# VectorE makes W1's low part ahead of ELU in the first two half-heads

### Which function is being tuned?

```python
def gat_layer(x, W, a_s, a_d, b, edge_index, concat):
    h = (x @ W).reshape(n, H, C)
    ...
    e = jax.nn.leaky_relu(alpha_s[src] + alpha_d[dst], NEG_SLOPE)
    m = jax.ops.segment_max(e, dst, num_segments=n)
    e = jnp.exp(e - m[dst])
    denom = jax.ops.segment_sum(e, dst, num_segments=n)
    alpha = e / (denom[dst] + EPS)
    out = jax.ops.segment_sum(h[src] * alpha[:, :, None], dst, num_segments=n)
    ...
h = gat_layer(x, W1, a_src1, a_dst1, b1, edge_index, concat=True)   # 8 heads
h = jax.nn.elu(h)
out = gat_layer(h, W2, a_src2, a_dst2, b2, edge_index, concat=True) # 1 head
```

### What was edited?

In half-heads 0 and 1, in a step that also works on the next half-head's weights, the W1 tile's low part is issued right behind the weights' low part, ahead of the exponent's terms, ELU, the exponent and h's low part. It was issued behind h's low part. The other half-heads keep their order.

```diff
@@ -1052,6 +1052,8 @@
                         w1_low(dve, at, j, w1_at[t])
                     if low is not None and not (first and low == NT - 1):
                         weights_low(dve, at, j + 1, low, par)
+                    if t in w1_at and s is not None and u in (0, 1):
+                        w1_low(dve, at, j, w1_at[t])
                     if t == sum_at and not first:
                         sum_low(dve, at, j + 1, par)
                     if s is not None and not first:
@@ -1064,7 +1066,7 @@
                         z_low(dve, at, j, k)
                     if 0 <= i < KT:
                         h_low(dve, at, j, i)
-                    if t in w1_at and s is not None:
+                    if t in w1_at and s is not None and u not in (0, 1):
                         w1_low(dve, at, j, w1_at[t])
                     if s is not None:
                         weights(dve, at, j + 1, s, tv)
```

### What did one profiled run look like?

The page is one execution under the profiler, slowest core; times in us unless marked ns, Lnnn a source line. Parts: engine busy times, 40 slices in busy tenths (PEclk is TensorE's granted clock), DMA queues, the critical chain, the costliest instruction groups (busy, mean ns, idle before and its releaser), DMA issues.

```text
span 1746.3 us, 23672 instructions
## 1 busy us (share of the span) xinstructions
PE 1714.1 (98%) x8766; PEld 903.8 (52%) x8766; DVE 1398.0 (80%) x2457; ACT 877.9 (50%) x1288; POOL 2.4 (0%) x12
## 2 busy tenths in 40 slices
PE   8999999899999999999999999999999999999999
PEld 3444444444454544545454544545454544579659
DVE  8989669888888888888878888888888877678821
ACT  5989665735363544535354544545353443458220
POOL 0000000000000000000000000000000000000000
PEclk9999999999999999999999999999999999999999
DMA  7444651322141313233133413223141314401001
GB/s 265 146 145 135 258 218 44 109 70 70 64 103 49 115 25 109 55 103 73 61 94 94 115 30 104 55 79 73 61 108 44 103 39 140 148 1 40 19 28 64
DMA packets 133747, 159.60 MB, mean 91 GB/s; under 512 B 21704, under 2 KB 98040, under 8 KB 132992
## 3 DMA queue, kind: packets, MB, share of 16 engines
q1 hardware_dynamic: 131504, 151.79, 28.7%
q10 hardware_dynamic: 2128, 6.29, 0.9%
HBM read 151.15 MB, written 6.91 MB: 91 GB/s over the span
## 4 chain that ended last, share of the span: by engine, by line
PE 87%; DVE 6%; ACT 4%; DMA 1%; issue 1%; ACTq 0%; SPq 0%; DVEq 0%
PE ps L1975 27%; PE ps L2008 20%; PE ps L1995 20%; PE ps L1864 9%; PE ps L2152 4%; PE ps L2160 3%; PE ps L1920 2%; DMA xt<-in_x_dram 1%; PE ps L1844 1%; PE ps L2096 1%; DVE ta L1182 1%; ACT tb L1729 1%; DVE junk_m L734 1%; ACT ta L1730 0%; ACT xh L1487 0%
## 5 line engine op out<-in xcount | busy, mean ns | idle before, releaser
L1975 PE MATMUL ps<-p_high,xh 128*128 128x512 f16 x720 | 273.7, 380 | 0.0
L1975 PE MATMUL ps<-p_low,xh 128*128 128x512 f16 x720 | 273.6, 380 | 0.0
L1975 PE MATMUL ps<-p_high,xl 128*128 128x512 f16 x720 | 273.5, 380 | 0.0
L1864 PE MATMUL ps<-dst_hot,src_hot 128*128 128x512 f16 x1024 | 224.9, 382 | 9.5 <-DVE dst_hot L759 8.6
L1995 PE MATMUL ps<-z_high,w_high 128*128 128x512 f16 x576 | 218.3, 379 | 7.8 <-DVE w_low L932 5.9
L1995 PE MATMUL ps<-z_high,w_low 128*128 128x512 f16 x576 | 218.3, 379 | 0.0
L1995 PE MATMUL ps<-z_low,w_high 128*128 128x512 f16 x576 | 218.3, 379 | 0.0
L1574 ACT ACTIVATE z_high<-work 128x512 f16<-128x512 f32 x96 | 60.6, 632 | 229.2 <-DVE work L924 229.2
L1864 PEld LDWEIGHTS ps<-dst_hot,src_hot 128*128 128x128 f16 x1024 | 100.0, 98 | 134.1 <-DVE src_hot L757 10.2
L1561 ACT ACTIVATE p_high<-tb 128x512 f16<-128x512 f32 x126 | 79.5, 631 | 143.5 <-DVE tb L888 143.5
L2008 PE MATMUL ps<-w_high,h_high 128*128 128x512 f16 x760 | 139.0, 326 | 0.9 <-DVE w_low L937 0.9
(11 more groups left out here) (266 smaller groups left out, 2886.0 us busy)
## 6 DMA issues: line engine op xcount, KB each, us to landing
w_raw<-in_L_gnn_W_dram SPq DMA_DIRECT2D x192, 384.0 KB, 3.6
wv<-in_L_gnn_W_dram SPq DMA_DIRECT2D x48, 384.0 KB, 3.8
work<-in_L_gnn_W_dram SPq DMA_DIRECT2D x12, 768.0 KB, 6.6
wv<-in_L_gnn_W_dram SPq DMA_DIRECT2D x12, 768.0 KB, 6.2
as_row<-logit_rows SPq DMA_DIRECT2D x16, 512.0 KB, 5.3
ab_rows<-ab_dram SPq DMA_DIRECT2D x15, 512.0 KB, 4.1
arow<-in_L_gnn_a_src_dram SPq DMA_DIRECT2D x8, 384.0 KB, 4.9
arow<-in_L_gnn_a_dst_dram SPq DMA_DIRECT2D x8, 384.0 KB, 6.2
```

The costliest lines, as they stand in the source:

```text
L1864: mm = pe.matmul(ps[:, b, :], src_hot[:, c % RING, b * P:(b + 1) * P], dst_hot[:, c % RING, :], start=(j == 0), stop=(j == CG - 1))
L1975: mm = pe.matmul(bank[(k + 1) % 2], a[:, s, kk], b[j][:, s, :], start=(s == 0 and n == 0), stop=(s == NT - 1 and n == 2))
```

### What were the times without the change?

| | us |
|---|---|
| median of 3 runs (1748.45 to 1752.27) | 1748.65 |
| the profiled execution's own time | 1748.07 |
| its span | 1746.3 |
| TensorE busy in the span (98%) | 1714.1 |
| VectorE busy (80%) | 1398.0 |
| ScalarE busy (50%) | 877.9 |
| TensorE at L1995 waiting for L932 (W1's low part), 3 times | 5.9 |

### Faster or slower?

About level: a run takes 0.14% less time than it did.

Over 22 runs of each kernel the median fell from 1750.74 us (1747.97 to 1754.25) to 1748.46 us (1746.11 to 1750.90): 2.28 us. The ratio is 0.9986, 95% interval 0.9980 to 0.9992, so 1.4 to 3.5 us of 1750.74. That is within 0.3%, and faster. The recorded ratios aren't quotients of the medians and can differ from these by 0.0002. Single runs of one kernel differ by more than the gain, and the two profiled executions show it: the one of after took 1750.09 us (span 1748.3), the one of before 1748.07 (span 1746.3).

What follows compares the result with a forecast made beforehand. TensorE was taken to bound the kernel, busy for 98% of the span. The second half-head's 1.9 us gain and the first's sum near -0.1 us gave together about -2.0 us: 1746.7 us, range 1745.1 to 1748.4.

Steps and rivals of the forecast that it cites:

- the wait of 1.91 us: Second half-head: TensorE's wait for a W1 tile's low part goes, and 1.9 us should stay to the end.
- the exponent's terms and ELU slip by 0.9 us: Second half-head: these start about 0.9 us later, but the weights behind them start when they did.
- Tile 2: Second half-head: the low part of one W1 tile, whose wait of 1.91 us was the gain claimed there.
- the loop of VectorE and ScalarE sets the end: First half-head: removing 3.06 us at an h tile only lengthens the denominator's 3.1 us wait, unless the loop shortens.
- step 6 costs the loop 1.1 us: First half-head: the exponent lands behind W1's late low part, and the weights come an estimated 1.1 us later.
- steps 8, 9 and 10 win 0.4 each: First half-head: W1's low part fills 0.32 us of idle time ahead of ELU; about 0.4 us won per step.
- TensorE's wait in the first half-head moves from the h tile to the denominator: First half-head: the 3.06 us wait shifts to the denominator, with a sum near -0.1 us.
- The strongest way to the other side: Both half-heads: step 6 keeps 1.1 us, later steps win nothing, delayed ELU takes 1.9 us back; 1749.8 us.

### Why was the prediction right in its sum, and where a step failed?

The main cause of the outcome is one wait of TensorE, in the second half-head. There it stood 1.91 us for the low part of W1's tile 2, because VectorE made that part behind the exponent's terms, ELU and h's low part. With the new order in the second half-head alone that half-head took 78.57 us against 80.25 in the old order at the same clock, 1.68 us less, and the kernel's ratio was 0.9991. With the new order in the first half-head alone it was 0.9995 with an interval over 1; the two intervals overlap, so it is the traces that tell the two half-heads apart. The sum 1.68 + 0.16 = 1.84 us from the traces lies inside the 1.4 to 3.5 us measured; the forecast was about 2.0 us, from 1748.65 to 1746.7. The level itself moved: with more runs the kernel before took 1750.74 us, and after 1748.46. As a time that lies just above the forecast's upper end of 1748.4; the change itself, 2.28 us, is near the forecast one.

- *In the second half-head the wait of 1.91 us goes and all of it stays to the end.* The wait went; the size was 0.2 us too large. TensorE was said to be busy from there to the next half-head, but 1.9 us sooner it meets a low part of W2 that isn't ready, and waits 0.23 us. Later half-heads give nothing back of it: with the second half-head alone changed each took its usual 78.26 to 78.28 us, beside the two around the halves' border, which took the 82.16 and 75.47 of before.
- *In the second half-head the exponent's terms and ELU slip by 0.9 us, and the weights start when they did.* So it was: in tile 2's step, counted from ELU's minimum, ELU started 1.74 us later before and 2.67 after, and the weights 4.81 us later in both.
- *Tile 2 was named as what is gained.* It isn't enough. With that tile alone moved the second half-head won 0.73 us, since TensorE then waited 1.19 us for tile 3. The change moves all four tiles, so the sum was untouched; but the prediction didn't ask whether the tiles behind the first keep up, and that they did was luck.
- *In the first half-head the loop of VectorE and ScalarE sets the end, so 3.06 us less at an h tile brings nothing.* That held: the half-head fell by 0.16 us, from 91.38 to 91.22.
- *In the first half-head step 6 costs the loop 1.1 us and steps 8, 9 and 10 win 0.4 each.* The sizes were near. The weights of step 6 started 3.38 us behind the weights' low part before and 4.34 after: 0.96 us. From one step's weights to the next it took 7.71, 7.70 and 7.71 us before, and 7.29, 7.29 and 7.41 after: 0.42, 0.41 and 0.30. With step 6 left in the old order the half-head took 90.29 us, and the kernel's ratio was 0.9984.
- *TensorE's wait in the first half-head moves from the h tile to the denominator.* This step failed. The denominator's wait stayed as it was (3.07 us before, 3.06 after). The time went to waits ahead of it: for h's bias on ScalarE 1.92 to 2.89 us, for W2's low part 0.90 to 2.18, and 0.50 stayed at the h tile. They belong to the same loop, and TensorE meets them before the denominator. The h2 tile that waits for W2's low part also fixes the last wait: the denominator starts 7.12 us behind it before and 7.13 after. The sum didn't depend on this step.
- *The strongest way to the other side, 1749.8 us: step 6 keeps its cost, the later steps win nothing, and the second half-head's delayed ELU takes its gain back.* Only the first part came. The later steps did win, and the weights behind the delayed ELU started when they did; the 0.23 us come from TensorE, which arrives sooner at a low part of W2.

The first pair of traces alone would have misled: it shows 3.38 us won in the second half-head. 1.7 us of that is TensorE's clock, and nothing ties it to the change: the clock also fell there with the new order in both half-heads but for step 6, and stayed up there with either half-head alone in the new order.

### What carries over to other kernels?

Ask of each wait of the busiest engine whether that engine sets the end of the stage. Where it does, as in the second half-head, the wait is won nearly whole; where a loop of two other engines does, as in the first, the wait only moves, and what counts is the loop's own length. An instruction moved ahead of others should go where its input is ready: in step 6 W1's high part came late, and everything behind the moved instruction paid 0.96 us, while in steps 8 to 10 it filled idle time and won. And when one tile of a stream is made earlier, look at the next ones: here the old wait had hidden that the next was 1.19 us late.

### What did the runs show of the hardware?

TensorE's clock fell to 1.2 GHz for a few microseconds once in the first 400 us of each of the six profiled executions, at another place nearly each time. Three kernels have the same first half-head. In before it fell 0.6 us behind the wait of 3.07 us that ended at 358 us. In the kernel with the second half-head alone changed and in the one with one tile moved, it fell in the last 0.7 us of the waits of 3.06 and 3.05 us that ended at 326 us, and not near 357.5, where they waited 2.82 and 2.75. With the first half-head alone changed it fell in the last 0.7 us of a wait of 2.89 us that ended at 315 us, and with both changed but for step 6 in the last 0.5 us of one of 3.07 us that ended at 357. With the whole change it fell at 60 us, behind two waits of 1.22, and the waits of 2.89 and 3.06 us later were followed by full speed. So a wait of about 3 us may cost a slow stretch or not. Inside the first half-head such a stretch cost nothing (91.41 and 91.36 us against 91.38), at the second half-head's start 1.7 us (81.93 against 80.25) and 1.4 (80.00 against 78.57). The Trainium skill, page "TensorE: Matmul & The Clock Gate", section "What's actually happening", says that the window in which TensorE's activity is watched is free-running and isn't reset by a kernel's start; the different places in these executions agree with that.
